# First keys of two token tiles made ahead of the first values, in an eight-core transformer block

### What does this kernel compute?

```python
def attn(x, W_Q, W_K, W_V, W_O):            # x: (2, 1024, 512), 16 heads of 128
    q = jnp.einsum('bsd,hed->bhse', x, W_Q)
    k = jnp.einsum('bsd,hed->bhse', x, W_K)
    v = jnp.einsum('bsd,hed->bhse', x, W_V)
    scores = jnp.einsum('bhse,bhme->bhsm', q, k) / math.sqrt(128)
    scores = jnp.where(causal, -1e9, scores)
    z = jnp.einsum('bhsm,bhme->bhse', softmax(scores), v)
    return jnp.einsum('bhse,hde->bsd', z, W_O)

def ffn(x, w1, w3, w2):                     # hidden 1365, weights cut to -s, 0, s
    h1, h3 = x @ w1q.T, x @ w3q.T
    return (silu(h1) * h3) @ w2q.T

x = x + layernorm(attn(layernorm(x), ...))
x = x + layernorm(ffn(layernorm(x), ...))
```

### What does the change do?

The key weights are issued third on the load queue, behind tiles 0 and 1, and so ahead of tile 2. Their rounding on ScalarE comes first in its list, and their low part moves from VectorE to GpSimd. A new function `first_keys` makes (K,0,0) in two halves: tiles 0 and 1 before any value, tiles 2 and 3 behind the values and the transpose of tile 4. The transposes of tiles 5 to 7 now come directly before the queries. Tile 7 is normalized on VectorE, and VectorE's and ScalarE's lists are reordered. In `first_values` the order of the second and third term is swapped for tiles 1 to 3; the fill products are 10, 2, 2 and 2 where they were 10, 2, 1 and 4.

```diff
--- before.py
+++ after.py
@@ -46,7 +46,7 @@
 TERMS = ((0, 0), (0, 1), (1, 0))
 XBANKS = 5
 
-AWAIT = 10, 2, 1, 4
+AWAIT = 10, 2, 2, 2
 LAST = HEADS - 1
 
 
@@ -60,7 +60,7 @@
 EARLY = (("V", 0, 0), ("V", 0, 1), ("K", 0, 0), ("Q", 0, 0), ("K", 0, 1))
 
 
-VECTOR_NORMS, SCALAR_NORMS = (0, 1, 2, 3, 6), (4, 5, 7)
+VECTOR_NORMS, SCALAR_NORMS = (0, 1, 2, 3, 6, 7), (4, 5)
 
 VARIANCES = ((0, 1), (1, 1), (2, 1), (3, 1), (4, 2), (6, 2))
 
@@ -513,14 +513,14 @@
             def load_first_v(half):
                 sp.dma_start(raw_v[:, v_half(half)], wv[0, :, v_half(half)]).then_inc(s_v0_in[half], 16)
 
-            for n in range(4):
+            for n in range(2):
+                load_x(n)
+            load_first_kq(0)
+            for n in range(2, 4):
                 load_x(n)
             for half in range(2):
                 load_first_v(half)
-            for n in range(4, 6):
-                load_x(n)
-            load_first_kq(0)
-            for n in range(6, KT):
+            for n in range(4, KT):
                 load_x(n)
             load_first_kq(1)
             sp.dma_start(mask[:, :], mask_in).then_inc(s_mask, 16)
@@ -618,7 +618,14 @@
                 nc.gpsimd.tensor_tensor(w_v[:, pair % 2, 1, :], raw_v[:, :], f32(w_v[:, pair % 2, 0, :]), ALU.subtract
                                         ).then_inc(s_v, 1)
 
+            def first_k_lo():
+                pool.wait_ge(s_kq0_hi, 1)
+                nc.gpsimd.tensor_tensor(w_kqo[:, 0, 1, 0:D], raw_kqo[:, 0:D], f32(w_kqo[:, 0, 0, 0:D]), ALU.subtract
+                                        ).then_inc(s_k0, 1)
+
             for n, count in VARIANCES:
+                if n == 2:
+                    first_k_lo()
                 x_rstd_of(n, count)
                 for k in range(n, n + count):
                     if k in SCALAR_NORMS:
@@ -711,20 +718,18 @@
                 nc.scalar.activation(w_kqo[:, 0, 0, half_of(half)], raw_kqo[:, half_of(half)], ACT.Copy
                                      ).then_inc(s_kq0_hi, 1)
 
+            first_kq_hi(0)
             x_hi(0)
             x_hi(1)
-            x_hi(2)
             first_v_hi(0)
             first_v_hi(1)
+            x_hi(2)
             x_hi(3)
-            first_kq_hi(0)
+            result_hi(("V", 0, 0))
+            first_kq_hi(1)
             x_norm(4)
             x_norm(5)
-            result_hi(("V", 0, 0))
-            x_norm(7)
-            x_hi(4)
-            first_kq_hi(1)
-            for n in range(5, KT):
+            for n in range(4, KT):
                 x_hi(n)
             kq_hi(1)
             result_hi(("V", 0, 1))
@@ -821,11 +826,6 @@
                 nc.vector.tensor_tensor(w_v[:, 0, 1, v_half(half)], raw_v[:, v_half(half)], f32(w_v[:, 0, 0, v_half(half)]),
                                         ALU.subtract).then_inc(s_v0[half], 1)
 
-            def first_k_lo():
-                dve.wait_ge(s_kq0_hi, 1)
-                nc.vector.tensor_tensor(w_kqo[:, 0, 1, 0:D], raw_kqo[:, 0:D], f32(w_kqo[:, 0, 0, 0:D]), ALU.subtract
-                                        ).then_inc(s_k0, 1)
-
             def x_lo(n):
                 dve.wait_ge(s_xhi, n + 1)
                 nc.vector.tensor_tensor(x_cols(1, n), xbank[n % XBANKS][:, :].rearrange("p (c q) -> p c q", c=C),
@@ -910,23 +910,24 @@
             x_statistics(0, 1)
             x_statistics(1, 1)
             early_norm(0)
-            x_statistics(2, 1)
             early_norm(1)
             x_lo(0)
+            x_statistics(2, 1)
+            x_lo(1)
+            x_statistics(3, 1)
             early_norm(2)
-            x_statistics(3, 1)
-            x_lo(1)
-            x_lo(2)
-            early_norm(3)
             first_v_lo(0)
             first_v_lo(1)
+            early_norm(3)
+            x_lo(2)
             x_statistics(4, 2)
+            x_statistics(6, 2)
             x_lo(3)
-            x_statistics(6, 2)
             early_norm(6)
+            early_norm(7)
+            x_lo(4)
             result_lo(("V", 0, 0))
-            first_k_lo()
-            for n in range(4, KT):
+            for n in range(5, KT):
                 x_lo(n)
             result_lo(("V", 0, 1))
             result_lo(("K", 0, 0))
@@ -1117,6 +1118,18 @@
                                                stop=(c == C - 1 and n == 2))
                 ins.then_inc(s_acc, 1)
 
+            def first_keys(tiles):
+
+                op, cols = ("K", 0, 0), slice(2 * tiles * P, 2 * (tiles + 1) * P)
+                for n, (a, b) in enumerate(((0, 0), (1, 0), (0, 1))):
+                    pe.wait_ge((s_kq0_hi, s_k0)[a], 1)
+                    pe.wait_ge((s_xhi, s_xlo)[b], 2 * (tiles + 1))
+                    for c in range(C):
+                        ins = nc.tensor.matmul(bank(op)[:, cols], w_kqo[:, 0, a, c * E:(c + 1) * E], xnt[:, b, c, cols],
+                                               start=(n == 0 and c == 0), stop=(n == 2 and c == C - 1))
+                if tiles:
+                    ins.then_inc(s_acc, 1)
+
             def queries(op):
                 head = op[1]
                 take_turn(op)
@@ -1158,7 +1171,7 @@
                 part, k = tile // 2, tile % 2
                 op = ("V", 0, part)
                 for n in parts:
-                    a, b = ((0, 0), (1, 0), (0, 1))[n]
+                    a, b = ((0, 0), (1, 0), (0, 1))[n] if tile == 0 else ((0, 0), (0, 1), (1, 0))[n]
                     pe.wait_ge((s_xhi, s_xlo)[a], tile + 1)
                     for c in range(C):
                         if tile == 0 and c % (C // 2) == 0:
@@ -1312,19 +1325,24 @@
                     ins.then_inc(s_x1t, 1)
 
 
-            for n in range(3):
+            for n in range(2):
                 keep_busy(AWAIT[n])
                 x_transpose(n)
+            keep_busy(AWAIT[2])
+            first_keys(0)
             keep_busy(AWAIT[3])
             first_values(0, range(2))
+            x_transpose(2)
+            first_values(0, range(2, 3))
+            first_values(1, range(2))
             x_transpose(3)
-            first_values(0, range(2, 3))
-            for tile in range(1, HK):
-                first_values(tile)
-            for n in range(4, KT):
+            first_values(1, range(2, 3))
+            first_values(2)
+            first_values(3)
+            x_transpose(4)
+            first_keys(1)
+            for n in range(5, KT):
                 x_transpose(n)
-            pe.wait_ge(s_k0, 1)
-            keys(("K", 0, 0))
             pe.wait_ge(s_kq, 1)
             pe.wait_ge(s_xlo, KT)
             queries(("Q", 0, 0))
```

### Where does the old version spend its time?

One profiled execution on the slowest core, in us unless ns is written; L12 is line 12 of the kernel. 1 busy time (PEld: TensorE's weight loads), 2 busy tenths in 40 slices (PEclk: granted clock), 3 DMA queues, 4 the chain that ended last, 5 costly groups with the idle time before them and its releaser, 6 DMA issues.

```text
span 354.8 us, 5274 instructions; the slowest of 8 cores (353.7 to 354.8 us)
## 1 busy us (share of the span) xinstructions
PE 345.0 (97%) x1980; PEld 299.8 (85%) x1980; DVE 261.9 (74%) x562; ACT 159.0 (45%) x334; POOL 92.7 (26%) x80
## 2 busy tenths in 40 slices
PE   7899999999999999999999999999999999999993
PEld 6888889889888898889888898898888978978872
DVE  6865495989762677866879678767797578778983
ACT  2485572447262352663442636443626345333320
POOL 4362840244221042412240412242401201211001
PEclk9999999999999999999999999999999999999998
DMA  6997285221962021222130011330110300920001
GB/s 189 317 259 220 92 264 151 59 75 46 262 194 78 2 78 32 69 63 87 60 91 0 30 61 59 91 89 1 36 54 2 89 0 15 262 84 0 0 2 59
DMA packets 9097, 32.13 MB, mean 91 GB/s; under 512 B 1136, under 2 KB 1264, under 8 KB 8304
## 3 DMA queue, kind: packets, MB, share of 16 engines
q1 hardware_dynamic: 9072, 31.79, 30.6%
HBM read 31.26 MB, written 0.52 MB: 90 GB/s over the span
## 4 chain that ended last, share of the span: by engine, by line
PE 91%; DVE 3%; DMA 2%; ACT 1%; issue 1%; SPq 0%; POOLq 0%; POOL 0%; DVEq 0%
PE score L1115 12%; PE accum L1115 12%; PE score L1191 9%; PE accum L1141 9%; PE accum L1127 6%; PE tp L1257 4%; PE tp L1209 4%; PE score L1397 4%; PE accum L1300 3%; PE tp L1300 3%; DMA raw_v<-wv 2%; PE tp L1259 2%; PE accum L1230 2%; PE accum L1425 2%; PE accum L1169 2%; PE score L1230 2%
## 5 line engine op out<-in xcount | busy, mean ns | idle before, releaser
L608 POOL TENSOR_TENSOR w_kqo<-raw_kqo,w_kqo 128x512 fp32r<-128x512 f32 x16 | 20.8, 1297 | 143.7 <-ACT w_kqo L685 143.7
L745 ACT ACTIVATE probs<-score,small 128x512 f32<-128x512 f32 x48 | 32.8, 687 | 55.5 <-DVE small L944 39.4
L1115 PE MATMUL score<-tokens,w_kqo 128*128 128x512 f32 x192 | 47.5, 396 | 0.0
L1115 PE MATMUL accum<-tokens,w_kqo 128*128 128x512 f32 x192 | 46.3, 390 | 0.0
L1115 PEld LDWEIGHTS accum<-tokens,w_kqo 128*128 128x128 f32 x192 | 36.0, 188 | 7.6
L1115 PEld LDWEIGHTS score<-tokens,w_kqo 128*128 128x128 f32 x192 | 35.1, 188 | 6.9
L598 POOL TENSOR_TENSOR w_kqo<-raw_kqo,w_kqo 128x1024 fp32r<-128x1024 f32 x14 | 33.6, 2398 | 13.4 <-ACT w_kqo L681 13.4
L1191 PE MATMUL score<-keys,qt 128*128 128x512 f32 x144 | 36.5, 396 | 0.3 <-DVE qt L838 0.2
L1141 PE MATMUL accum<-w_v,tokens 128*128 128x512 f32 x144 | 33.5, 391 | 0.0
L1191 PEld LDWEIGHTS score<-keys,qt 128*128 128x128 f32 x144 | 26.2, 188 | 6.7 <-DVE qt L838 0.7
L1141 PEld LDWEIGHTS accum<-w_v,tokens 128*128 128x128 f32 x144 | 26.8, 188 | 5.5
(11 more groups left out here) (165 smaller groups left out, 750.3 us busy)
## 6 DMA issues: line engine op xcount, KB each, us to landing
raw_kqo<-wkqo SPq DMA_DIRECT2D x14, 512.0 KB, 4.3
ternary_f<-w SPq DMA_DIRECT2D x2, 2816.0 KB, 13.7
raw_kqo<-wkqo SPq DMA_DIRECT2D x18, 256.0 KB, 2.9
raw_v<-wv SPq DMA_DIRECT2D x7, 512.0 KB, 4.2
ternary_f<-x SPq DMA_DIRECT2D x8, 256.0 KB, 7.9
ternary_f<-w SPq DMA_DIRECT2D x1, 1536.0 KB, 11.7
tokens_f<-w SPq DMA_DIRECT2D x1, 1536.0 KB, 9.7
ternary_f<-w SPq DMA_DIRECT2D x1, 1280.0 KB, 8.9
```

The costliest lines, as they stand in the source:

```text
L608: nc.gpsimd.tensor_tensor(w_kqo[:, n % 2, 1, 2 * D:3 * D], raw_kqo[:, 2 * D:3 * D], f32(w_kqo[:, n % 2, 0, 2 * D:3 * D]), ALU.subtract).th ...
L745: nc.scalar.activation(probs[:, PLACES[n]:PLACES[n] + HALF], score[n][:, :], ACT.Exp, bias=negmax[:, t:t + 1], scale=1.0 if n == 1 else -1 ...
L1115: ins = nc.tensor.matmul(bank(op)[:, :], w_kqo[:, head % 2, a, c * E:(c + 1) * E], xnt[:, b, c, half_of(half)], start=(c == 0 and n == 0), ...
```

### How long did it take before?

| | before |
|---|---|
| median of 3 runs | 356.71 us (356.49 to 356.99) |
| profiled execution's own time | 356.66 us |
| its span on the slowest core | 354.8 us (cores: 353.7 to 354.8) |
| mean granted TensorE clock of the cores | 0.995 to 0.998 |
| PE busy | 345.0 us (97%) |
| DVE (VectorE) busy | 261.9 us (74%) |
| ACT (ScalarE) busy | 159.0 us (45%) |
| POOL (GpSimd) busy | 92.7 us (26%) |
| PE's share of the chain that ended last | 91% |
| PE busy from 0 to 6.00 us / 6.00 to 11.20 us | 4.45 / 3.85 us |
| PE busy from 11.20 to 18.30 us / 18.30 to 24.60 us | 6.97 / 6.25 us |

### What was expected?

The prediction took TensorE to bound the kernel, with the queries' start deciding. Later value weights (+0.6), keys moved forward (-1.4) and a wait before the queries (+1.6) summed to +0.8 us, so 357.5 us, range 356.0 to 358.5.

### What happened to the run time?

Change in run time: +0.71%.

| | before | after |
|---|---|---|
| median | 356.85 us (4 runs, 356.49 to 357.02) | 359.45 us (4 runs, 358.77 to 359.83) |
| ratio, 95% interval | | 1.0071 (1.0058 to 1.0085) |
| profiled execution's own time | 356.66 us | 359.83 us |
| its span on the slowest core | 354.8 us (core 3) | 358.0 us (core 2) |
| PE busy | 345.0 us | 345.8 us |

What follows compares the result with a forecast made beforehand.

Steps and rivals of the forecast that it cites:

- The sign and the place: Slower by 0.2%, through a later start of the queries; chances: slower 0.45, within 0.2% 0.33, faster by over 0.2% 0.22.
- TensorE bounds the start, and a later start of the queries reaches the end unchanged: TensorE has 91% of the chain of waits, start included; behind the queries a dense TensorE hands any shift to the end.
- Half of the keys, 1.4 us, leaves the stretch because it runs in idle time: Half of the keys' 2.75 us runs before the values, in time that fill products and waits held: 1.4 us less.
- The value weights land 0.6 us later: On the load queue the value weights go from fifth to sixth place, so the values start about 0.6 us later.
- TensorE waits before the queries for the split of tile 7, 1.6 us: Before the queries, transposes cover 1.3 of 2.9 us for one transpose, one rounding and three low parts: 1.6 us wait.
- The sum of the three terms, 0.8 us: At the queries' start, +0.6 for the load, -1.4 for the keys, +1.6 for the wait: +0.8 us, so 357.5 us.
- The other side, 355.6 us, if only 0.3 us were waited: Value weights land no later, splits of tiles 5 to 7 overlap the transposes better; nearly all 1.4 us is kept.

### Why was the prediction wrong?

The kernel took 359.45 us and the forecast was 357.5 us with a range of 356.0 to 358.5. The sign and the place were right and the size was not.

**The main cause**, in two parts. TensorE waits 2.2 us on every core for the low part of tile 7, in front of the queries, and these start 12.5 us behind the first values on six cores and 12.9 us on two, against 11.36 us before (11.97 us on one core). With that wait filled with useless products, and so nothing else changed, the kernel took 357.82 us, 1.2 us above the 356.66 us of the kernel before beside it. And on some cores the wait is followed by about 3.4 us at a granted clock of 0.50, which costs such a core 1.5 us; the slowest core sets the time, and with the fills, where no core of the profiled execution falls to 0.50, the time was 1.63 us less than the changed kernel's. 1.2 and 1.6 us make 2.8 us; beside the changed kernel the kernel before took 356.85 us, so that 2.6 us were measured. In the profiled execution a third part came on top: the slowest core, at 358.0 us, also had its value weights late, and its queries started 1 us behind those of the other core with the low clock, which ended at 357.0 us.

Point by point:

- *TensorE bounds the start, and a later start of the queries reaches the end unchanged.* Right. 1.2 us later there, and with the wait filled 1.2 us later at the end.
- *Half of the keys, 1.4 us, leaves the stretch because it runs in idle time.* Right for the stretch: behind the values the keys take 1.5 us (18.53 to 20.04 us on core 0) where they took 2.8. Wrong for the time ahead of it, which was not free. Where nothing else holds them, in the kernel before and with the keys whole, the values start 0.8 us behind the start of their weights' rounding; by an estimate from this the early half held them up by 0.4 to 1.5 us on six of eight cores. With the keys made whole again and the loads left as changed, the values started at 10.38 to 10.76 us on five cores, against 11.07 to 11.94 us. By luck this did not show in the time, as the value weights were ready about that much sooner than before: ScalarE's list now has their rounding ahead of that of tile 2. Besides, the transpose of tile 2, some 0.4 us by the pitch of the others, now stands behind the first values and not ahead of them; that term was missing.
- *The value weights land 0.6 us later.* Wrong. Their rounding began at 10.01 to 10.96 us before, on seven of the cores behind other work of ScalarE and not for the load, and in the changed kernel at 8.89 to 10.40 us on seven cores and at 11.16 on one. The pitch of 0.6 us was read from two landings on one core and does not carry over. The values started at 11.4 us on average in both kernels, so the net term was 0, but for another reason: on most cores they now wait for the early half of the keys and not for the load.
- *TensorE waits before the queries for the split of tile 7, 1.6 us.* The right mechanism, mis-sized: 2.2 us. The sum was made from one transpose, one rounding and three low parts as if VectorE were free. With tile 7 normalized on ScalarE again the wait was 1.78 us, close to that sum; the remaining 0.42 us came from VectorE's list, which held one more normalization, of 0.53 us, and where tile 6's took 1.51 us and not 0.54, beside a subtraction of 1.30 us on GpSimd. Moving the transposes of tiles 5 to 7 ahead of the second half of the keys, alone, left the queries where they were (12.52 us behind the values); that and tile 7 on ScalarE together brought them to 11.45 us and the kernel to 356.87 us, the time of before (ratio 1.0005, 0.9996 to 1.0015).
- *The sum of the three terms, 0.8 us.* For the queries' start this was near the measured 1.2 us, by luck, because the errors offset each other (0 for the load, 0.4 for the transpose, 2.2 for the wait). **The step that failed is the last one, that a wait costs only its own length.** TensorE's clock was taken as 1.00 throughout, as all stretches of before up to the last showed it. After the 2.2 us of idle it fell to half on two cores of eight, and one such core is enough for the time of all. That is the 1.6 us that the fills gave back, and without it the time, 357.8 us, lies in the range.
- *The other side, 355.6 us, if only 0.3 us were waited.* Not reached. Even with both orders given back the queries came 11.45 us behind the values, with 0.38 us waited, and the kernel was no faster than before.

The Trainium skill, page "TensorE: Matmul & The Clock Gate", section "What's actually happening", says that a gate passes the array's clock at half rate or in full, by how busy the array has been. The trace agrees: 0.50 and 1.00 are the levels seen after the wait, on the cores that fell and on those that did not.

The page "SBUF — State Buffer" of the Trainium skill, section "SBUF: two separate sides", says that VectorE and GpSimd share a pair of ports as an exclusive lock, held for a whole instruction by the one that starts first if VectorE's is of a form that needs the pair, so that the other fully blocks. The normalization of 1.51 us, which began 0.06 us behind a subtraction of 1.30 us on GpSimd and ended 0.27 us behind its end, agrees with that. With tile 7 normalized on ScalarE GpSimd's subtraction began only after the normalization of tile 6, and this took 0.55 us: so the overlap costs the time. That the lock is the reason is argued and not shown.

What stays open: how much of the changed kernel's 1.6 us is in some executions a late load and not the clock. In its four executions the slowest core always had a mean clock of 0.993 or 0.994, which speaks for the clock. The kernel with the transposes moved alone took 359.23 us although its longest wait before the queries was 0.95 us. In its profiled execution no core fell to 0.50 and a single core's value weights came 1.5 us late; in two of the other three the slowest core had a mean clock of 0.993 and 0.990, and behind which wait that came no trace shows.

### What carries over to other kernels?

Work moved forward into idle time can free nothing if it was what covered a latency further on, as the keys did here for the split of tile 7: look at what the moved work stood in front of, and follow the other engines' lists to the same point. A wait of TensorE of some 2 us has to be priced twice, by its length and by the clock that may follow, and on eight cores the worst core pays; a few products of no use in the wait were worth 1.6 us here. Before a rearrangement, lay the lists of all engines side by side, and look at what runs on GpSimd beside a step of VectorE.

### What did the runs show of the hardware?

- The idle of 2.2 us is the same on all eight cores, yet only two of them (four or five by the mean clocks of the other executions) then showed the clock of 0.50; the others stayed at 1.00. With a wait of 1.78 us, in two profiled executions, none of the sixteen cores fell to 0.50, but all of them fell to 0.81 from 27 or 28 us on; in the other executions of that kernel nine of the sixteen cores that escaped the 0.81 have a span 1.5 us or so longer than the rest and a lower mean clock. With the keys made whole again one core fell to 0.50 behind a wait of 1.84 us, and two with waits of 1.85 and 1.86 us did not. With waits of 0.40 us (the fills, six executions) and 0.38 us (both orders given back, ten executions) no core's span or mean clock shows a fall; what lies between is open.
- The kernel with tile 7 normalized on ScalarE and that with the keys whole ran at a granted clock of 0.81 from some 25 to 28 us to about 187 us in the profiled ones, and took 377.3 to 378.6 us in every one, while the kernel before, on the same chips, took 356.7 (one of its 22 executions beside them took 396.78 us, with mean clocks of 0.845 to 0.915 on cores 4 to 7). The kernel with tile 7 on ScalarE and the transposes moved, which differs by the order of TensorE's start alone, ran at 1.00 in its profiled execution and had mean clocks of 0.994 or more in all ten. The two kernels with 0.81 keep TensorE as busy as the others, and no reason shows in the profile. The Trainium skill ("TensorE: Matmul & The Clock Gate", section "Seeing it yourself") tells of a peak-current limiter that takes a whole die to 13/16 of the clock. The level agrees with 0.81. The reach does not: with the keys whole, cores 2 and 3 ran at 0.81 and core 0 of the same die at 1.00, as these two windows of the same execution show, core 3 first and then core 0 (columns: length; busy time of PE, PEld, DVE, ACT and POOL; granted clock; DMA share; GB/s).

```profile
32.00:100.00 68.00, 68.00 (x365) 61.40 (x364) 46.11 (x102) 32.55 (x70) 22.06 (x13) 0.81 0.34 103
```

```profile
32.00:100.00 68.00, 68.00 (x414) 60.62 (x415) 52.01 (x115) 35.46 (x76) 24.26 (x14) 1.00 0.39 127
```

- The cores fell to that level in pairs of neighbours: in all 14 executions of these two kernels the cores with a mean clock of 0.91 or 0.92 were whole pairs out of (0, 1), (2, 3), (4, 5) and (6, 7), from one pair to all four, and in the 396.78 us of the kernel before they were two whole pairs.
- With the same order of loads the rounding of the value weights began between 8.9 and 11.9 us, by core and execution, mostly as soon as the load had landed. Four cores in all the profiled executions began it after 11.1 us; they ended at 357.3 to 358.0 us, three of them with a stretch of low clock besides.
